# Copying one projection out of PSUM on VectorE instead of ScalarE, in 29 of 128 steps of a bidirectional Mamba block

## The chip, the cores and the metric

One Trainium2 chip, all eight cores. Each core computes one of the eight sequences of the batch with the same program; no core talks to another. The time is that of the device in microseconds, of the slowest core.

## What is computed

The input is x of shape (8, 2048, 1024). Per sequence: a layer norm gives xn; two Mamba blocks run over xn, one forwards and one backwards in time; their outputs are joined and projected; a feed-forward net with ternary weights gives a gate; the result is x + s * silu(ffn(xn)). The part that matters here:

```python
xz = x @ win.T
u, z = jnp.split(xz, 2, axis=-1)
u = silu(causal_conv4(u) + bconv)          # 4 taps along time, one filter per channel
dbc = u @ wx.T                             # -> dt (64), B (16), C (16)
delta = softplus(dt @ wdt.T + bdt)
h_t = exp(delta_t * A) * h_(t-1) + (delta_t * u_t) * B_t      # 16 states per channel
y_t = sum_n h_t[n] * C_t[n] + u_t * Dp
out = (y * silu(z)) @ wout.T
```

## The kernel before

**Tiling.** The 2048 inner channels are 16 tiles of 128 (`NET`), the 2048 times 4 chunks of 512 (`TC`). A step `s` is one tile in one chunk of one direction: 2 x 4 x 16 = 128 steps, the first 64 forwards, the others backwards (their scans run over reversed views). `info(s)` gives chunk turn `j = s // 16`, tile, direction. The 16 states of a step are four groups of four (`G = 4 s + g`), and a group is worked on as two halves of two states (1024 columns each). Everything else (casting and quantizing the feed-forward weights, folding the output weights, the feed-forward net itself) is strewn between these steps by a planner (`Plan`), as units of TensorE and their evacuations and sweeps on ScalarE.

**Engines in a step.** There is no automatic ordering: each engine has one program in a fixed order, and they meet at semaphores.
- ScalarE: `decay` (line 1170) makes exp(delta A) of a half by two instructions of 512 columns. Half 0 goes to SBUF (`hb`), half 1 to PSUM banks 2 and 3 (`ps`). Half 1 waits until both scans of the group before have run, since these banks hold one group. `keep_carry` (line 1178) copies the last states of a group for the next chunk; it waits for both scans of that group. Also `silu_u`, `silu_z` (each with a table load ahead or behind), `put_du`, `delta_exp`, `delta_ln`, the evacuations (line 1189, 1192), the sweeps over the weights (lines 1210, 1219, 1228), and `put_u`.
- VectorE: two scans per group (line 1407), of 1024 columns. The first takes the decay from SBUF and the product with B from PSUM banks 0 and 1, the second the decay from PSUM banks 2 and 3. `times_c` (line 1418) multiplies half 1 by C, waits for `keep_carry` of the same group, and runs after the next group's first scan. Once a step `delta_u` (line 1387), `gate` (line 1426, PSUM times SBUF) and, until step 55, `cap` (line 1431).
- GpSimd: `times_b` for half 1 (line 1632), `times_c` for half 0 (line 1656; it waits for VectorE's `times_c` of the same group), and DMAs that cast weights (lines 1594, 1602, 1608, 1689). The cast for the next weight tile (line 1594) waits until the projection that last used the buffer is done.
- TensorE: the product with B of half 0 (line 798), the sum over states (line 840), the projections `u` and `z` (line 711), the convolution (line 741), the planned units (855, 866, 877).
- SyncE issues the other loads and stores.

**The u tile.** The u of a step's tile is computed `LEAD = 19` steps ahead: in step `s` tile `a = s + 19` is projected (from step 3 on, one tile a step). TensorE projects it into bank 5 (`MU`), after the unit between the second and third group; `put_u(a)` copies the raw tile from PSUM into the ring `uraw` (two places) and, unless it is the direction's last chunk, its last three columns in time into `utail`, for the next chunk's convolution; the last of these instructions frees the bank. TensorE then projects z into the same bank, and later convolves `uraw`. `put_u` waits for the projection of `a` and for the convolution of `a - 2`.

**The order around the change**, in step `s` with `G0 = 4 s`. ScalarE (lines 1302 to 1320): `decay(G0+3, 0)`, `keep_carry(G0+1)`, `decay(G0+2, 1)`, an evacuation, a sweep, **`put_u`**, `delta_ln`, `carry_factor`, a sweep, `decay(G0+4, 0)`, `keep_carry(G0+2)`, `decay(G0+3, 1)`. VectorE: `scan(G0+2, 0)`, `cap`, `times_c(G0+1)`, `scan(G0+2, 1)`, `scan(G0+3, 0)`, `times_c(G0+2)`, `scan(G0+3, 1)`.

Of the kernel before, what the change touches and what calls it, by code (L numbers as in the profile page):

```python
# [17 lines left out]
TC = 512  # L18
# [18 lines left out]
def info(s):  # L37
    j, et = divmod(s, NET)
    fwd = j < NCH
    return j, et, fwd, (j if fwd else 2 * NCH - 1 - j), (0 if fwd else 1)  # L40


def u_tiles(s):
    if s < 3:
        return (16 + 2 * s, 17 + 2 * s)
    return (s + LEAD,) if s + LEAD < NSTEP else ()


def coming(s, k):
# [364 lines left out]
def build_program():  # L414
# [37 lines left out]
    with ExitStack() as ctx:  # L452
# [580 lines left out]
        def scalar_program(act):  # L1033
# [16 lines left out]
            def put_u(a):  # L1050
                j, et, fwd, c, half = info(a)
                bk = turn["u", a][0]
                complete(act, "u", a)
                if a >= 2:
                    complete(act, "conv", a - 2)
                op = act.activation(out=ring(uraw, a, 2), in_=bank(bk), func=AF.Copy)
                if j % NCH != NCH - 1:
                    src = bank(bk)[:, TC - 3:TC] if fwd else bank(bk)[:, 0:3]
                    op = act.activation(out=tail_sl(j, et), in_=src, func=AF.Copy)
                op.then_inc(free[bk], 1)  # L1060
# [207 lines left out]
            for s in range(NSTEP):  # L1268
                G0 = s * NG
                us = u_tiles(s)  # L1270
                jd = coming(s, 13)
                more = s + 1 < NSTEP
                keep_carry(G0 - 1)
                decay(G0, 1)
                if s == 0:
                    put_x(6)
                    put_x(7)
                evac(s, "0")
                if s >= 1:
                    evac(s, "silu")  # L1280
                    for a in u_tiles(s - 1):
                        silu_u(a)
                    silu_z(s)
                if s == 1:
                    act.wait_ge(diagB0_done, NG)
                if s in (2, 3):
                    put_x(4 * s)
                    put_x(4 * s + 1)
                decay(G0 + 2, 0)
                keep_carry(G0)  # L1290
                decay(G0 + 1, 1)
                evac(s, "1")
                if s in (2, 3):
                    put_x(4 * s + 2)
                    put_x(4 * s + 3)
                late = s > NSTEP - LEAD
                if s + 2 < NSTEP and not late:
                    delta_exp(s + 2)
                if more:
                    put_du(s + 1)  # L1300
                sweep(s, "1")
                decay(G0 + 3, 0)
                if s in (1, 2):
                    rstd(s + 1)
                keep_carry(G0 + 1)
                decay(G0 + 2, 1)
                evac(s, "1b")
                sweep(s, "1b")
                for a in us:
                    put_u(a)  # L1310
                if jd == 2 * NCH - 1:
                    put_dbc(jd)
                if s + 2 < NSTEP and late:
                    delta_exp(s + 2)
                if s + 2 < NSTEP:
                    delta_ln(s + 2)
                    if carried(s + 2):
                        carry_factor(s + 2)
                sweep(s, "2")
                decay(G0 + 4, 0)  # L1320
                keep_carry(G0 + 2)
                decay(G0 + 3, 1)
                evac(s, "2")
                if jd is not None and jd < 2 * NCH - 1:
                    put_dbc(jd)
                sweep(s, "3")
                decay(G0 + 5, 0)
                sweep(s, "3b")
# [3 lines left out]
        def vector_program(dve):  # L1332
# [77 lines left out]
            def times_c(G):  # L1410
                s, g = divmod(G, NG)
                q = s // NET * NG + g
                if carry_out(s):
                    dve.wait_ge(carry_a, keep_no(G))
                dve.wait_ge(scanned, 2 * G + 2)
                if s % NET == 0:
                    dve.wait_ge(ld_C[q % 5], 16 * (q // 5 + 1))
                dve.tensor_mul(out=hb_half(G, 1), in0=hb_half(G, 1),  # L1418
                               in1=ring5(Csl, q)[:, 1024:2048]).then_inc(c_done, 1)
# [9 lines left out]
            def cap(s):  # L1429
                taken_out(dve, "delta", s)  # L1430
                dve.tensor_scalar(out=spe[:], in0=spe[:], scalar1=math.exp(SPCAP), scalar2=None,
                                  op0=ALU.min).then_inc(capped, 1)

            def out_add(n, bk, h_=0, of=1):
                complete(dve, "outT", n)
                if n < 3 * NKD:
                    dve.wait_ge(ld_gx[n % 3], 32 * (n // 3 + 1))
                else:
                    dve.wait_ge(ld_x[n - 3 * NKD], x_turn(n - 3 * NKD) + 32)
                op = dve.tensor_add(out=out_x(n),  # L1440
                                    in0=bank(bk).bitcast(BF16)[:, h_ * TC:(h_ + 1) * TC],
                                    in1=out_x(n))
                if h_ == of - 1:
                    op.then_inc(free[bk], 1)
# [75 lines left out]
            for s in range(NSTEP):  # L1520
                G0 = s * NG
                scan(G0, 0)
                if s + 1 < NSTEP:
                    delta_u(s + 1)
                if s >= 1:
                    times_c(G0 - 1)
                else:
                    norm(6)
                    norm(7)
                if s in (1, 2):  # L1530
                    stats(4 * s + 4)
                    stats(4 * s + 5)
                scan(G0, 1)
                units(s, 0)
                if s == 0:
                    diag_b0(3)
                if s in (1, 2):
                    stats(4 * s + 6)
                    stats(4 * s + 7)
                    moments(s + 1)  # L1540
                scan(G0 + 1, 0)
                if s >= 1:
                    gate(s - 1)
                times_c(G0)
                total(s, "1")
                scan(G0 + 1, 1)
                units(s, 1)
                scan(G0 + 2, 0)
                if s < NQ:
                    cap(s + 2)  # L1550
                if s in (1, 2):
                    shift(s + 1)
                    norm(4 * s + 4)
                    norm(4 * s + 5)
                times_c(G0 + 1)
                scan(G0 + 2, 1)
                units(s, 2)
                total(s, "2")
                if s in (1, 2):
                    norm(4 * s + 6)  # L1560
                    norm(4 * s + 7)
                scan(G0 + 3, 0)
                times_c(G0 + 2)
                total(s, "3")
                scan(G0 + 3, 1)
                units(s, 3)
                total(s, "3b")
# [592 lines left out]
```

## Time and profile before

| | us |
|---|---|
| median of 3 runs | 2994.04 |
| lowest, highest | 2993.95, 3006.14 |
| the profiled execution | 2997.99 |
| its span on the slowest core (core 3) | 2996.2 |
| spans of the other cores | 2965.9 to 2988.5 |

| engine | busy us | share of the span |
|---|---|---|
| VectorE (DVE) | 2819.6 | 94% |
| ScalarE (ACT) | 2519.3 | 84% |
| TensorE (PE) | 2422.1 | 81% |
| GpSimd (POOL) | 2388.3 | 80% |

A step takes some 21 to 25 us. In a row of the timeline the first number is the start in us, the second the duration, then engine, line, operation, what it writes and reads, and in brackets the idle time of the engine before it with what ended it. Ends of one row and starts of the next overlap by some 0.08 us, since an engine's instructions are pipelined.

### The profile page before, as it was taken

Reading aid. Unit: us, or ns where it says so; the run is one execution under the profiler, and the core shown is the slowest. Engines: PE = TensorE matmul, PEld = TensorE weight load, DVE = VectorE, ACT = ScalarE, POOL = GpSimd, SP = SyncE. Lnnn points to the kernel's source line nnn. Section 1 sums busy time; section 2 is a strip of 40 time slices with the busy share of each in tenths; the row PEclk is TensorE's granted clock in tenths of the full one; section 3 lists DMA queues with packets and bytes.
Section 4 is the critical chain, followed back from the end, with each engine's and each line's share of the span. In section 5 each row is a group of like instructions: output and inputs, shape, how many; then the busy total and the mean of one; then the engine's idle time right before and its main releaser. Section 6 shows DMA issues by size and latency. Waiting matters only on the chain.

```text
span 2996.2 us, 55230 instructions; the slowest of 8 cores (2965.9 to 2996.2 us)
## 1 busy us (share of the span) xinstructions
PE 2422.1 (81%) x14504; PEld 1167.9 (39%) x14504; DVE 2819.6 (94%) x2037; ACT 2519.3 (84%) x4340; POOL 2388.3 (80%) x1770
## 2 busy tenths in 40 slices
PE   6567786888877788788888888888888888788886
PEld 3233343433433333334444444444444434343443
DVE  5899998999989999899999999999999999999996
ACT  3689998999989999888988899889988877666672
POOL 2579887987877888799988788888888888777773
PEclk9778898999998889899999999999999999899997
DMA  9869877777674656533243323522253443635344
GB/s 209 207 148 207 180 148 157 159 166 181 168 187 134 173 163 161 157 110 93 95 111 123 101 85 88 148 91 97 83 131 101 137 129 101 199 123 169 118 142 122
DMA packets 359629, 419.73 MB, mean 140 GB/s; under 512 B 105376, under 2 KB 279840, under 8 KB 347552
## 3 DMA queue, kind: packets, MB, share of 16 engines
q1 hardware_dynamic: 334944, 380.90, 44.8%
q0 software_dynamic: 23376, 34.91, 8.2%
q8 instruction: 129, 2.11, 0.3%
q14 instruction: 172, 1.41, 0.2%
q10 hardware_dynamic: 1008, 0.40, 0.1%
HBM read 381.49 MB, written 77.91 MB: 153 GB/s over the span
## 4 chain that ended last, share of the span: by engine, by line
ACT 27%; PE 25%; issue 15%; DVE 13%; DMA 6%; POOL 6%; SPq 6%; ACTq 1%; DVEq 0%; POOLq 0%
DVE hb L1407 9%; ACT ps L1170 8%; PE ps L711 6%; ACT hb L1170 5%; PE ps L840 4%; PE ps L877 3%; PE ps L866 3%; POOL hb L1656 3%; DVE hb L1418 2%; POOL hb L1632 2%; ACT L1170 2%; PE ps L798 2%; ACT L1069 2%; SPq L1827 2%; ACT uring L1069 2%
## 5 line engine op out<-in xcount | busy, mean ns | idle before, releaser
L1656 POOL TENSOR_TENSOR hb<-hb,Csl 128x1024 bf16<-128x1024 bf16 x512 | 1086.5, 2122 | 393.6 <-DVE hb L1418 368.1
L1407 DVE TENSOR_TENSOR_SCAN hb<-ps,hb 128x1024 bf16<-128x1024 f32 x512 | 1168.3, 2282 | 34.9 <-ACT ps L1170 29.8
L1407 DVE TENSOR_TENSOR_SCAN hb<-hb,ps 128x1024 bf16<-128x1024 bf16 x512 | 1157.3, 2260 | 17.7 <-PE ps L806 15.2
L1632 POOL TENSOR_TENSOR hb<-du,Bsl 128x1024 bf16<-128x1024 bf16 x512 | 1087.3, 2124 | 21.9 <-DMA Bsl<-bc_scr 18.9
L1170 ACT ACTIVATE ps<-delta,A_sb 128x512 f32<-128x512 bf16 x1024 | 661.0, 678 | 93.5 <-DVE hb L1407 93.0
L1170 ACT ACTIVATE hb<-delta,A_sb 128x512 bf16<-128x512 bf16 x1024 | 681.6, 716 | 54.7 <-PE ps L840 52.6
L840 PE MATMUL ps<-hb,ident 128*128 128x512 bf16 x2048 | 555.6, 396 | 204.0 <-POOL hb L1656 200.2
L711 PE MATMUL ps<-xn,win 128*128 128x512 bf16 x1920 | 498.1, 407 | 26.0 <-ACT duT L1104 24.3
L798 PE MATMUL ps<-Bsl,duT 128*128 128x128 bf16 x4096 | 333.2, 228 | 180.0 <-DVE hb L1407 164.0
L1418 DVE TENSOR_TENSOR hb<-hb,Csl 128x1024 bf16<-128x1024 bf16 x512 | 357.2, 698 | 41.6 <-ACT hcar L1178 37.3
L798 PEld LDWEIGHTS ps<-Bsl,duT 128*128 128x128 bf16 x4096 | 262.3, 102 | 320.3 <-issue 287.6
L840 PEld LDWEIGHTS ps<-hb,ident 128*128 128x128 bf16 x2048 | 191.2, 100 | 486.6 <-issue 307.1
L711 PEld LDWEIGHTS ps<-xn,win 128*128 128x128 bf16 x1920 | 190.5, 103 | 279.9 <-issue 103.0
L866 PE MATMUL ps<-xn,slab 128*128 128x512 bf16 x1024 | 249.1, 387 | 46.1 <-ACT big L1192 41.9
L877 PE MATMUL ps<-big,slab 128*128 128x512 bf16 x1024 | 253.6, 392 | 24.1 <-ACT misc L1196 15.1
L1170 ACT ACT_TABLE_LOAD x127 | 162.9, 1283 | 25.3 <-PE ps L840 23.1
L892 PE MATMUL ps<-big,slab 128*128 128x512 bf16 x768 | 180.0, 384 | 2.2 <-DMA big<-y_scr 2.2
L1178 ACT ACTIVATE hcar<-hb 128x4 f32<-128x4 bf16 x384 | 77.5, 202 | 120.3 <-DVE hb L1407 119.4
L1643 POOL TENSOR_TENSOR hb<-hb,acar 128x2 bf16<-128x2 bf16 x384 | 126.4, 329 | 56.2 <-POOL hb L1632 1.7
L866 PEld LDWEIGHTS ps<-xn,slab 128*128 128x128 bf16 x1024 | 92.9, 99 | 144.8 <-issue 57.1
L855 PE MATMUL ps<-big,slab 128*128 128x512 bf16 x512 | 124.1, 386 | 30.8 <-ACT ev L1189 18.9
L877 PEld LDWEIGHTS ps<-big,slab 128*128 128x128 bf16 x1024 | 93.6, 100 | 124.5 <-issue 39.1
(111 smaller groups left out, 2524.4 us busy)
## 6 DMA issues: line engine op xcount, KB each, us to landing
win<-winq SPq DMA_DIRECT2D x208, 256.0 KB, 3.0
arena<-w1t_sl SPq DMA_DIRECT2D x64, 512.0 KB, 7.2
slab<-w1q SPq DMA_DIRECT2D x32, 1024.0 KB, 5.0
arena<-w2t_sl SPq DMA_DIRECT2D x64, 512.0 KB, 5.0
slab<-w2q SPq DMA_DIRECT2D x32, 1024.0 KB, 5.0
slab<-wp_scr SPq DMA_DIRECT2D x24, 1024.0 KB, 5.6
Csl<-bc_scr SPq DMA_DIRECT2D x32, 512.0 KB, 8.1
y_scr<-yb SPq DMA_DIRECT2D x128, 128.0 KB, 1.9
```

What stands on the lines that cost most here:

```text
L711: mm = pe.matmul(out=bank(bk), lhsT=win_sl(i)[:, k * P:(k + 1) * P], rhs=xn_sl(k, c), start=(k == 0), stop=(k == NKD - 1))
L798: mm = pe.matmul(out=ps[:, n * TC + k * P:n * TC + (k + 1) * P], lhsT=ring(duT, s, 2)[:, k * P:(k + 1) * P], rhs=diagB_sl(j, g)[:, i * P:( ...
L840: mm = pe.matmul(out=bank(YB), lhsT=ident[:], rhs=ring(hb_sl(G), n, GN), start=False, stop=(g == NG - 1 and n == GN - 1))
L866: mm = pe.matmul(out=bank(MB), lhsT=slab_sl(i)[:, o:o + P], rhs=xn_sl(k, c), start=(k == 0), stop=(k == NKD - 1))
L877: mm = pe.matmul(out=bank(MB), lhsT=slab_sl(i)[:, ft * P:(ft + 1) * P], rhs=ring(big, ft, NFT), start=(ft == 0), stop=(ft == NFT - 1))
L892: mm = pe.matmul(out=bank(bk), lhsT=slab_sl(i)[:, k * P:(k + 1) * P], rhs=ring(big, k, 32), start=(k == 0), stop=(k == 31))
L1170: act.activation(out=bank(n) if p_ else ring(hb_sl(G), n, GN), in_=ring(delta, s, 3), func=AF.Exp, scale=A_sb[:, col:col + 1]) \
L1407: dve.tensor_tensor_scan(out=h, data0=d0, data1=d1, initial=0.0, op0=ALU.mult, op1=ALU.add).then_inc(scanned, 1)
L1418: dve.tensor_mul(out=hb_half(G, 1), in0=hb_half(G, 1), in1=ring5(Csl, q)[:, 1024:2048]).then_inc(c_done, 1)
L1632: pool.tensor_mul(out=hb_half(G, 1).rearrange("p (n t) -> p n t", n=2), in0=ring(du, s, 2).unsqueeze(1).broadcast_to([P, 2, TC]), in1=bcas ...
L1643: pool.tensor_add(out=o, in0=o, in1=acar_sl(s)[:, a0:a0 + 2]) \
L1656: pool.tensor_mul(out=hb_half(G, 0), in0=hb_half(G, 0), in1=ring5(Csl, q)[:, 0:1024]).then_inc(pc_done, 1)
```

## The change

In the steps 3 to 31, `put_u` leaves ScalarE's program and stands in VectorE's, between `times_c(G0 + 1)` and `scan(G0 + 2, 1)`. It makes the same one or two copies, with the same waits and the same release of the bank. 29 tiles (a = 22 to 50) are concerned; a = 48 to 50 have no copy of the last columns. The first 22 tiles and those from step 32 on stay on ScalarE.

```diff
+def u_by_vector(s):
+
+    return 3 <= s < 2 * NET
...
                 for a in us:
-                    put_u(a)
+                    if not u_by_vector(s):
+                        put_u(a)
...
+            def put_u(a):
+                j, et, fwd, c, half = info(a)
+                bk = turn["u", a][0]
+                complete(dve, "u", a)
+                complete(dve, "conv", a - 2)
+                op = dve.tensor_copy(out=ring(uraw, a, 2), in_=bank(bk))
+                if j % NCH != NCH - 1:
+                    src = bank(bk)[:, TC - 3:TC] if fwd else bank(bk)[:, 0:3]
+                    op = dve.tensor_copy(out=tail_sl(j, et), in_=src)
+                op.then_inc(free[bk], 1)
...
                 times_c(G0 + 1)
+                if u_by_vector(s):
+                    for a in u_tiles(s):
+                        put_u(a)
                 scan(G0 + 2, 1)
```

## Rows read from the trace of the kernel before

**Rows 1.** The page, busy us, share of the span and instructions of each engine
```profile
PE 2422.1 (81%) x14504; PEld 1167.9 (39%) x14504; DVE 2819.6 (94%) x2037; ACT 2519.3 (84%) x4340; POOL 2388.3 (80%) x1770
```
**Rows 2.** Stages: length, busy PE, PEld, DVE, ACT, POOL, granted clock, DMA share, GB/s
```profile
203.20:453.80 250.60, 194.21 (x1076) 90.69 (x1077) 242.06 (x170) 235.39 (x412) 217.19 (x151) 0.90 0.86 179
341.10:362.40 21.30, 17.01 (x105) 8.25 (x104) 21.10 (x16) 21.24 (x37) 17.52 (x13) 1.00 0.77 173
486.50:528.70 42.20, 33.77 (x201) 16.54 (x202) 42.20 (x31) 41.56 (x72) 37.16 (x29) 0.88 0.68 168
528.70:827.40 298.70, 247.69 (x1518) 120.20 (x1516) 278.25 (x197) 295.92 (x521) 253.57 (x209) 0.97 0.73 169
597.60:620.40 22.80, 19.45 (x123) 9.56 (x122) 21.39 (x17) 22.74 (x40) 19.44 (x17) 1.00 0.75 165
```
**Rows 3.** VectorE's groups, 528.7 to 827.4 us: busy, mean ns, idle before, releaser
```profile
L1407 DVE TENSOR_TENSOR_SCAN hb<-ps,hb 128x1024 bf16<-128x1024 f32 x53 | 121.2, 2287 | 11.1 <-ACT ps L1170 10.5 <-issue 0.2
...
L1418 DVE TENSOR_TENSOR hb<-hb,Csl 128x1024 bf16<-128x1024 bf16 x52 | 35.7, 686 | 8.6 <-ACT hcar L1178 8.2 <-DVE hb L1407 0.2
L1426 DVE TENSOR_TENSOR yb<-ps,zb 128x512 bf16<-128x512 f32 x13 | 8.7, 667 | 0.7 <-PE ps L840 0.7
```
**Rows 4.** Timeline of ScalarE in step 23: start, duration, instruction
```profile
658.69 0.59 ACT L1056 ACTIVATE uraw<-ps 128x512 bf16<-128x512 f32 x1
659.16 0.18 ACT L1059 ACTIVATE utail<-ps 128x3 bf16<-128x3 f32 x1
659.21 0.22 ACT L1136 ACTIVATE dt<-spe 128x1 f32<-128x1 bf16 x1
...
662.38 0.21 ACT L1178 ACTIVATE hcar<-hb 128x4 f32<-128x4 bf16 x1
```
**Rows 5.** Timeline of VectorE in step 23
```profile
657.94 0.67 DVE L1418 TENSOR_TENSOR hb<-hb,Csl 128x1024 bf16<-128x1024 bf16 x1
658.54 2.27 DVE L1407 TENSOR_TENSOR_SCAN hb<-ps,hb 128x1024 bf16<-128x1024 f32 x1
```
**Rows 6.** Instructions on uraw, 176.7 to 852.7 us: ScalarE's idle time before them
```profile
  PE ps L711: 6.2, 13
```
**Rows 7.** Timelines of steps 20 and 21: TensorE, VectorE, ScalarE
```profile
584.67 2.51 PE L855 MATMUL ps<-big,slab 128*128 128x512 bf16 x8 [2.09 <-ACT ev L1189]
586.98 3.00 PE L711 MATMUL ps<-xn,win 128*128 128x512 bf16 x8
...
609.75 1.89 PE L711 MATMUL ps<-xn,win 128*128 128x512 bf16 x8
...
589.35 2.28 DVE L1407 TENSOR_TENSOR_SCAN hb<-ps,hb 128x1024 bf16<-128x1024 f32 x1
...
590.13 0.60 ACT L1056 ACTIVATE uraw<-ps 128x512 bf16<-128x512 f32 x1 [0.48 <-PE ps L711]
...
593.84 0.20 ACT L1178 ACTIVATE hcar<-hb 128x4 f32<-128x4 bf16 x1
```
**Rows 8.** A stretch of step 20 by busy time (columns as in rows 2)
```profile
586.00:589.00 3.00, 3.00 (x8) 1.06 (x7) 3.00 (x4) 3.00 (x6) 2.60 (x4) 0.50 0.67 156
```
**Rows 9.** Timelines of step 8: VectorE, GpSimd
```profile
310.78 2.83 DVE L1418 TENSOR_TENSOR hb<-hb,Csl 128x1024 bf16<-128x1024 bf16 x1
...
307.53 0.59 POOL L1594 DMA_DIRECT2D win<-win_sl_f  x1 [2.48 <-PE ps L711]
...
310.93 2.12 POOL L1632 TENSOR_TENSOR hb<-du,Bsl 128x1024 bf16<-128x1024 bf16 x1
```
**Rows 10.** VectorE's products with C in steps 4 to 14 (columns as in rows 3)
```profile
L1418 DVE TENSOR_TENSOR hb<-hb,Csl 128x1024 bf16<-128x1024 bf16 x44 | 38.2, 868 | 3.2 <-ACT hcar L1178 3.1
```
**Rows 11.** Timeline of ScalarE in step 15
```profile
464.56 1.24 ACT L1219 ACTIVATE arena<-arena,cst,gacc 128x1024 f32<-128x1024 f32 x1 [9.15 <-DMA arena<-w1t_sl]
```
**Rows 12.** Timelines of step 23: VectorE's gate, GpSimd's product beside it
```profile
651.36 0.69 DVE L1426 TENSOR_TENSOR yb<-ps,zb 128x512 bf16<-128x512 f32 x1 [0.40 <-PE ps L840]
...
649.79 2.13 POOL L1632 TENSOR_TENSOR hb<-du,Bsl 128x1024 bf16<-128x1024 bf16 x1
```

## The prediction

> **What bounds the kernel now.** I read the page first (busy shares), then the busy time by stage, then VectorE's groups in the stage of interest, and last the timelines of single steps. The page makes VectorE the likely bound: 94% of the span against ScalarE's 84% [rows 1]. That is an average over stages with different limits, and the change touches only steps 3 to 31, from 176.7 us (the first scan of step 3) to 852.7 us (the first scan of step 32). Cut there, the picture splits in two [rows 2].
>
> Steps 16 and 17, and step 10, are VectorE's: 42.20 us busy of 42.20, and 21.10 of 21.30. But in the stage 528.7 to 827.4 us, the thirteen steps 18 to 30, VectorE works 278.25 us of 298.7 and ScalarE 295.92. There a step lasts as long as ScalarE's list of work (22.74 of 22.8 us in step 21), and VectorE's groups say what it waits for: 10.5 us for ScalarE's decays ahead of the second scans and 8.2 us for the carries that ScalarE keeps, ahead of the products with C [rows 3]. So VectorE has 20.4 us to spare there, 1.57 us a step, in gaps that end with ScalarE. Steps 4 to 14 (203.2 to 453.8 us) are mixed: 242.06 us of 250.6 for VectorE, 235.39 for ScalarE.
>
> Two things follow. Work taken from ScalarE in steps 18 to 30 shortens them; work given to VectorE in the steps that it paces lengthens them. The sum is the difference of the two.
>
> **Price of the moved work.** ScalarE loses one 512-column copy a step, 0.59 us long, started when the data wait allows; the next start is 0.47 us later, and that of the 3-column copy (0.18 us long) 0.05 us before its follower [rows 4]. ScalarE is thus relieved of 0.52 us a step (0.48 in steps 29 to 31, which belong to the last chunk and copy no columns). No table load goes or comes: the copies stand between functions that need none beside them.
>
> VectorE's trace has no plain copy out of PSUM. Nearest rows: the gate (one PSUM source, 512 columns, bf16 out) takes 0.667 us [rows 3], and ScalarE's own copy of the tile 0.59 us [rows 4]. These are the two ends, and I take the gate's, as it is VectorE's. Instructions start 0.07 us before the row ahead ends (657.94 + 0.67 against 658.54) [rows 5], so the copy costs the queue 0.59 us. For the 3-column copy there is only ScalarE's, 0.18 us long, 0.05 us in the queue [rows 4]; I take 0.07. Together **0.66 us a step**, between 0.52 (ScalarE's price) and 0.75 (the gate's longest, 0.69 us [rows 12], with nothing overlapped). The Trainium skill (VectorE: DVE Perf Modes, the section on the TRN2 errata) prices VectorE at 120 cycles plus the columns out of PSUM, 632 cycles at 0.96 GHz or 0.66 us as an estimate, and ScalarE at 172 plus the columns at 1.2 GHz, 0.57 us; by it the move costs more than it frees.
>
> The copy also brings waits: for the projection of u (TensorE) and for the convolution two tiles back, long past. Behind the wait on VectorE's queue stand the third group's second scan and everything after it, and ScalarE's next carry and decay wait for that scan. In step 23 the projection is ready: VectorE would reach the copy at 658.54 us, ScalarE's own copy began at 658.69 without a wait [rows 4, 5]. In ten of the 29 steps (8, 11, 13, 20, 22, 26, 27, 28, 30, 31) it ends 0.2 to 0.6 us after VectorE gets there; ScalarE itself waited for it 13 times, 6.2 us in all [rows 6]. Step 20 is the example: eight matmuls take 3.00 us against 1.89 in step 21, VectorE would be free at 589.35, the matmuls end at 589.98 and ScalarE starts at 590.13 [rows 7]. At 586 to 589 us the granted clock is 0.50, the lower level (1.2 GHz) [rows 8]; in step 21 it is 1.00 (2.4 GHz) [rows 2]. TensorE had stood idle 2.09 us before, waiting for a bank that ScalarE empties [rows 7]. So the copy delays the scan by 0.66 us in 19 steps and by up to 1.4 us in ten.
>
> **Steps 3 to 17.** Where VectorE has no gap, the 0.66 us is lost in full: steps 10, 16 and 17, 2.0 us. In steps 4, 6 to 9 and 11 to 13 something hides it. The third group's product with C, 0.68 us elsewhere, is stretched there: 2.83 us in step 8. It starts at 310.78 and ends 0.56 us after GpSimd's product, which runs from 310.93 to 313.05 [rows 9]. GpSimd's place in time is set by its weight cast, which waited 2.48 us for the same projection of u [rows 9], and not by the new copy. So if VectorE comes 0.66 us later (1.4 us with the late projection), it ends at the same time. The stretches of the eight steps are 0.43, 0.95, 0.39, 2.15, 0.99, 1.38, 0.58 and 1.33 us, 8.2 us together (the group's mean is 0.868 us over 44 in steps 4 to 14 and 0.686 in steps 18 to 30, which makes 8.0) [rows 3, 10]; only where they are below the delay is something lost: 0.23, 0.27, 0.1 and 0.1 us (steps 4, 7, 12, 13), 0.7 us. The Trainium skill (SBUF — State Buffer, the section on SBUF's two separate sides) calls this an exclusive pair of ports that GpSimd shares with VectorE's instructions of two SBUF inputs: by it the stretch is a wait that can absorb, and the row's common end speaks for that. Were the stretch the product's own cost, these eight steps would lose 8 x 0.66 = 5.3 us instead of 0.7 and the whole gain would all but vanish. Steps 3, 5 and 14 have small waits for ScalarE beside the copy; I give them 0.1 us together. Step 15 has a stall of 9.15 us in which ScalarE waits for a DMA [rows 11]; it absorbs what step 14 shifts. Sum of the losses: 2.0 + 0.7 + 0.1 = **2.8 us**.
>
> **Steps 18 to 30.** For the gain of 0.52 us to reach the end of a step, the loop VectorE, ScalarE, VectorE must not close: the third group's second scan, now 0.66 us later, has to end before ScalarE's carry. In step 23 the scan ends at 660.81 (658.54 + 2.27), so then 661.47; the carry starts at 662.38, then 661.86 [rows 4, 5]. 0.4 us is left. The next second scan waited for ScalarE, so its gap takes VectorE's extra work. VectorE's load becomes 278.25 + 13 x 0.66 = 286.8 us, ScalarE's wall 298.7 - 13 x 0.52 = 291.9 us: ScalarE stays the bound. Seven steps (18, 19, 21, 23, 24, 25, 29) gain 0.52 us, 3.6 us. In the six with a late projection ScalarE is also rid of its own wait (0.48 us in step 20 [rows 7]), but must wait for the scan: in step 20 that ends at 590.13 + 0.66 + 2.28 = 593.1 us, and the carry began at 593.84, so 0.66 us a step, 4.0 us. Sum of the gains: **7.6 us**. What is late next is VectorE itself, 5 us of the stage away.
>
> **After step 30** nothing changes but the time at which things start. Step 31 and the start of the fifth chunk wait on loads of B and C rows; I let the shift pass.
>
> **The sum** against the profiled execution: 2998.0 us (span 2996.2) + 2.8 - 7.6 = 2993.2 us. That execution lies 4.0 us above the median of the three runs, 2994.04, so the forecast is **2989.2 us**, 0.16% less. A measurement here tells about 0.5% (15 us) from no change: I call this no difference.
>
> **The rivals.**
> 1. *VectorE takes the bound in steps 18 to 30 too.* Place: the loop above. It decides once the delay of the scan passes 1.05 us (0.66 us and the 0.4 us left), and each late projection does that. Then the seven plain steps gain nothing and the late ones lose 0.7 us each: 2.8 + 4.2 = +7 us, **3001 us**; with the full 0.66 us in all of steps 3 to 17 as well, 3008. For it: ten late projections, and the 0.4 us rests on one step. Against it: 20.4 us of gaps [rows 3]. Chance 0.2.
> 2. *GpSimd holds the copy up.* GpSimd's product with C starts about 0.2 us after VectorE's, just when the copy would run, and takes 2.1 us; if the copy has to wait as the product in step 8 does, it costs 2.1 us more. Paced steps pay all of it (15 x 2.1 = 31 us), the thirteen others what passes their gaps (2.76 - 1.57 = 1.2 us each, 15 us): about +46 us, **3040 us**. Against it: the gate at 651.36 us, with one operand in PSUM, lies wholly inside GpSimd's product of 649.79 to 651.92 and takes 0.69 us, its usual time [rows 12]. The Trainium skill (VectorE: DVE Perf Modes, on why PSUM operands drop a tier) says a PSUM source uses only one read port; by that rule this rival doesn't occur. Chance 0.03.
> 3. *The gain is swallowed downstream.* The loads of chunk five hang on the queue of SyncE, not on the engines; then the 7.6 us ends in a longer wait after step 30 and the loss of 2.8 us stays, or that is swallowed too: 0 to +3 us, **2996 us**. For it: ScalarE's stall of 9.15 us in step 15 [rows 11] is of this kind. Chance 0.2.
> 4. *More is gained.* The steps of the mixed stage that wait for ScalarE (5, 8, 9, 11, 13) also win 0.5 us (2.5 us), the late projections give back all of their wait (1 us more), and only steps 10, 16 and 17 lose: 2.0 - 7.6 - 1.0 - 2.5 = -9.1 us, **2985 us**. Chance 0.1.
>
> **How the numbers follow.** Forecast 0.45, rivals 0.2, 0.03, 0.2 and 0.1, the last 0.02 unnamed. The forecast's own width is from the copy's bounds: at 0.52 us a step the losses fall by about 1 us and the gains grow by as much (2987), at 0.75 it is 2991. With the spread of the slowest core's DMA stalls (the runs of before span 12 us) the range that holds eight in ten is **2980 to 3003 us**; it takes in rivals 1, 3 and 4 at their likeliest and leaves out rival 2. Faster by over 0.5% (below 2979): only the far end of rival 4, 0.05. Slower by over 0.5% (above 3009): rival 2 and the end of rival 1, 0.07. Within: 0.88.
>
> **What would show it.** In the changed profile the copy out of PSUM should stand on VectorE with about 0.66 us and x29, and ScalarE's with x99. In steps 18 to 30 the period should fall from 22.76 to about 22.25 us, ScalarE staying busy throughout, and VectorE's idle before the second scans and the products with C should fall from 18.7 us to about 5. Steps 10, 16 and 17 should last 0.66 us longer, step 8 as long as before with its stretched product about 1.4 us shorter. I am wrong if the copy takes over 1 us (rival 2), if VectorE is busy all through steps 18 to 30 (rival 1), or if the first scan of step 31 comes 5 us earlier and the fifth chunk doesn't (rival 3).

## The result and the profile after

| | before | after |
|---|---|---|
| median of 20 runs each, us | 2995.44 | 2986.05 |
| ratio after to before, 95% interval | | 0.9962 [0.9946, 0.9977] |
| profiled execution, its longest span, us | 2997.99, 2996.2 | 2981.45, 2979.6 |

The kernel became 0.38% faster, about 11 us. In some executions of either kernel the cores of one die show a lower granted clock and take some per cent longer, so the medians are of all runs, but the ratios leave such executions out, and the rows for e5 and e8 below use only cores and runs without it. The forecast was 4.8 us, or 0.16%. The time lies in the range and under the 0.5% that I had named, but the interval excludes that nothing changed, and the forecast has less than half of the gain. The sum hides more than that, as the stages show. Each value below is the mean over the eight cores of one profiled execution, measured between the first scans of two steps. "After 30" runs from the first scan of step 31 to the end of the last scan, some 41 us ahead of the kernel's end.

| us | 3 to 9 | 10 to 14 | 15 to 17 | 18 to 30 | after 30 |
|---|---|---|---|---|---|
| before | 161.4 | 112.1 | 71.2 | 300.4 | 2119.2 |
| after | 162.6 | 109.4 | 71.8 | 292.2 | 2117.1 |
| change | +1.2 | -2.6 | +0.6 | -8.2 | -2.1 |
| forecast | +0.6 | +0.9 | +1.3 | -7.6 | 0 |

(The forecast's 2.8 us are here laid to the stages of its steps: 4, 7 and the 0.1 us; 10, 12 and 13; 16 and 17.) Steps 18 to 30 came near the forecast; steps 10 to 14 got shorter where I had them longer. Of the other differences, that of 3 to 9 is just above what code that is the same shows, and those of 15 to 17 and after 30 are within it (below).

The page of the changed kernel, busy us, share of the span and instructions of each engine. VectorE gained 55 instructions and 10.3 us, ScalarE lost 55 and 14.6 us [rows 1]:

```profile
PE 2414.4 (81%) x14504; PEld 1165.2 (39%) x14504; DVE 2829.9 (95%) x2092; ACT 2504.7 (84%) x4285; POOL 2393.0 (80%) x1770
```

The changed kernel by stage (columns as in rows 2; the slowest core, 5): steps 10 to 14, step 10, step 11, steps 16 and 17 with the edges that [rows 2] has, and steps 18 to 30.

```profile
344.60:454.20 109.60, 92.20 (x544) 43.91 (x541) 108.75 (x87) 108.41 (x175) 92.33 (x59) 0.98 0.78 160
344.60:366.40 21.80, 19.02 (x108) 8.87 (x105) 21.80 (x19) 21.52 (x35) 17.46 (x12) 0.92 0.81 172
366.40:388.30 21.90, 18.27 (x110) 8.68 (x109) 21.72 (x19) 21.84 (x36) 18.68 (x13) 1.00 0.70 165
483.00:527.00 44.00, 35.02 (x202) 16.82 (x202) 43.60 (x36) 41.99 (x69) 36.62 (x29) 0.84 0.68 155
527.00:818.90 291.90, 244.23 (x1520) 118.63 (x1521) 286.14 (x221) 288.97 (x496) 253.48 (x208) 0.98 0.69 173
```

The last row is 291.90 us long, VectorE 286.14 us busy (286.8 forecast). The 291.9 us in the prediction were ScalarE's wall alone; with the gains that it then adds up, the stage was forecast at 298.7 - 7.6 = 291.1 us. Step 10 is filled by VectorE, as forecast, and 0.5 us longer than in [rows 2], where I had 0.66.

VectorE's groups in steps 18 to 30 of the changed kernel (columns as in rows 3):

```profile
L1413 DVE TENSOR_TENSOR_SCAN hb<-ps,hb 128x1024 bf16<-128x1024 f32 x53 | 120.9, 2281 | 2.9 <-ACT ps L1175 2.8
L1424 DVE TENSOR_TENSOR hb<-hb,Csl 128x1024 bf16<-128x1024 bf16 x52 | 35.2, 677 | 0.2
L1445 DVE CAST uraw<-ps 128x512 bf16<-128x512 f32 x13 | 8.9, 682 | 1.5 <-PE ps L716 1.5
L1448 DVE CAST utail<-ps 128x3 bf16<-128x3 f32 x11 | 1.6, 150 | 0.0
```

The 10.5 us for decays became 2.8, the 8.2 us for carries nothing, together 2.8 where I expected about 5. New is 1.5 us for the projection of u.

Tiles of the changed kernel, instructions on them over all steps (duration ns min/median/max, first and last start); then VectorE's timeline of step 20:

```profile
L1445 DVE CAST uraw<-ps x29: 677/683/692, 196.6 to 835.3; 128x512 bf16<-128x512 f32 x29
...
L1448 DVE CAST utail<-ps x26: 147/151/155, 197.2 to 766.5; 128x3 bf16<-128x3 f32 x26
```
```profile
585.96 0.68 DVE L1424 TENSOR_TENSOR hb<-hb,Csl 128x1024 bf16<-128x1024 bf16 x1
586.56 0.68 DVE L1445 CAST uraw<-ps 128x512 bf16<-128x512 f32 x1
587.16 0.15 DVE L1448 CAST utail<-ps 128x3 bf16<-128x3 f32 x1
587.23 2.27 DVE L1413 TENSOR_TENSOR_SCAN hb<-ps,hb 128x1024 bf16<-128x1024 f32 x1
```

The copies cost the queue 587.16 - 586.56 = 0.60 and 587.23 - 587.16 = 0.07 us: 0.67 a step, priced at 0.66. By the price in the Trainium skill (VectorE: DVE Perf Modes, the section on the TRN2 errata) the large copy lasts 0.66 us, as an estimate; the trace has 0.683.

The same step on TensorE in the changed kernel (start, duration, the idle time before in brackets). Before, the idle time here was 2.09 us and the eight matmuls then took 2.51 and 3.00 us [rows 7]:

```profile
581.42 1.89 PE L860 MATMUL ps<-big,slab 128*128 128x512 bf16 x8 [1.07 <-ACT ev L1194]
583.14 1.89 PE L716 MATMUL ps<-xn,win 128*128 128x512 bf16 x8
```

The slow matmuls I had taken as given. Here TensorE idles 1.07 us, and its clock does not fall. Over the thirteen steps the mean core idled 2.0 us at this place before and 1.1 after, and it had 6.75 stretches at the lower clock (25.2 us in all) before and 3.4 (11.5 us) after.

### The profile page after: what moved, and what is told of

It is laid out like the page before. It is cut to its first block, busy times and chain, and to the rows that moved or that the text cites. A ratio compares the mean times of both kernels' runs of the same rounds, so it can differ in the third digit from the quotient of the medians.

```text
span 2979.6 us, 55230 instructions; the slowest of 8 cores (2960.9 to 2979.6 us)
## 1 busy us (share of the span) xinstructions
PE 2414.4 (81%) x14504; PEld 1165.2 (39%) x14504; DVE 2829.9 (95%) x2092; ACT 2504.7 (84%) x4285; POOL 2393.0 (80%) x1770
## 4 chain that ended last, share of the span: by engine, by line
ACT 29%; PE 27%; issue 16%; DVE 13%; POOL 7%; DMA 4%; SPq 3%; ACTq 1%; DVEq 0%; POOLq 0%
DVE hb L1413 9%; ACT ps L1175 8%; PE ps L716 7%; PE ps L845 5%; ACT hb L1175 5%; PE ps L871 3%; PE ps L882 3%; POOL hb L1676 3%; POOL hb L1652 3%; DVE hb L1424 2%; ACT L1175 2%; ACT L1074 2%; PE ps L803 2%; ACT uring L1074 2%; PE ps L746 1%
## 5 line engine op out<-in xcount | busy, mean ns | idle before, releaser
L716 PE MATMUL ps<-xn,win 128*128 128x512 bf16 x1920 | 488.4, 401 | 26.5 <-ACT duT L1109 20.4
L1424 DVE TENSOR_TENSOR hb<-hb,Csl 128x1024 bf16<-128x1024 bf16 x512 | 349.6, 683 | 24.3 <-ACT hcar L1183 20.7
```

Of the source, the lines that this page charges most:

```text
L716: mm = pe.matmul(out=bank(bk), lhsT=win_sl(i)[:, k * P:(k + 1) * P], rhs=xn_sl(k, c), start=(k == 0), stop=(k == NKD - 1))
L1424: dve.tensor_mul(out=hb_half(G, 1), in0=hb_half(G, 1), in1=ring5(Csl, q)[:, 1024:2048]).then_inc(c_done, 1)
```

## The experiments

Four questions were open: whether the two ranges of steps act alone, what the clock contributes, which of the two engines pays, and whether the copy's place matters. Stage means as above (e5: its cores 4 to 7 alone, whose values before are 161.2, 111.9, 71.1 and 300.3 us):

| us | 3 to 9 | 10 to 14 | 15 to 17 | 18 to 30 | after 30 | ratio to before [95%] |
|---|---|---|---|---|---|---|
| before | 161.4 | 112.1 | 71.2 | 300.4 | 2119.2 | |
| after | 162.6 | 109.4 | 71.8 | 292.2 | 2117.1 | 0.9962 [0.9946, 0.9977] |
| e1 late steps | 162.3 | 112.1 | 69.3 | 292.0 | 2116.8 | 0.9954 [0.9936, 0.9972] |
| e2 early steps | 162.8 | 109.7 | 71.9 | 299.9 | 2117.1 | 0.9993 [0.9980, 1.0005] |
| e3 filled before | 160.5 | 111.0 | 70.3 | 296.0 | 2115.7 | 0.9975 [0.9959, 0.9990] |
| e4 filled after | 163.2 | 109.4 | 70.8 | 291.8 | 2114.6 | 0.9951 [0.9935, 0.9966] |
| e5 vector only | 161.5 | 111.7 | 72.6 | 298.0 | 2117.0 | 1.0007 [0.9948, 1.0066] |
| e6 scalar less | 159.8 | 109.9 | 70.2 | 293.1 | 2118.3 | 0.9950 [0.9926, 0.9974] |
| e7 copied twice | 165.3 | 113.5 | 74.0 | 298.5 | 2113.5 | 0.9976 [0.9941, 1.0010] |
| e8 behind scan | 166.0 | 109.5 | 73.2 | 291.8 | 2115.8 | none |
| e9 chosen | 161.0 | 110.3 | 70.7 | 291.3 | 2117.6 | 0.9953 [0.9940, 0.9966] |
| e10 wider | 160.6 | 109.4 | 70.7 | 291.7 | 2116.9 | 0.9976 [0.9958, 0.9994] |

Code that is the same gives up to 1 us of difference in 3 to 9 (before 161.4, e1 162.3), 2 us in 15 to 17 (71.2, 69.3), which has the DMA stall of [rows 11], 1.3 us in 3 to 17 together (e9 342.0, e10 340.7), 0.5 us in 18 to 30 (300.4, 299.9) and 5.7 us after 30 (2119.2, e7 2113.5). In 10 to 14 it gives 112.1 twice, but 110.3 and 109.4 in e9 and e10. Differences below these are not read.

### The two ranges apart: e1 and e2

```diff
 def u_by_vector(s):
-    return 3 <= s < 2 * NET
+    return 18 <= s < 31        # e1
+    return 3 <= s < 18         # e2
```

> The change in the steps 18 to 30 alone. Theory of the prediction (P): these thirteen steps are ScalarE's, so they fall by 7.6 us (mean of the cores, from the first scan of step 18 to that of step 31; 8.2 us in the changed kernel), and steps 3 to 17 stay at 344.7 us; whole kernel 0.9973. Theory of the clock (C): the same sum, but only part of it (13 x 0.52 = 6.8 us) is ScalarE's shorter list; with it the time that TensorE stands idle before its unit falls from 2.1 to at most 1.7 us and the stretches at the lower clock from 5 to 9 a core in these steps to 3 or 4. Rival: the gain comes only if the early steps are changed too (the two stages are linked by the planner's DMAs); then under 4 us here.

> The change in the steps 3 to 17 alone. P: VectorE paces them, loss of 2.8 us there (mean of the cores, first scan of step 3 to that of step 18), kernel 1.0009. C: what the changed kernel shows, -0.8 us there, because steps 10 to 14 fall by 2.6 us: TensorE isn't idle for 2.1 us before its unit, keeps the higher clock, the projection of u is in time, GpSimd's cast isn't held up and VectorE's third product with C isn't stretched; kernel 0.9997. Both: steps 18 to 30 stay at 300.4 us.

By stage: e1, core 3, steps 10 to 14 and 18 to 30; then e2, core 5, the same.

```profile
342.30:454.20 111.90, 92.53 (x538) 43.96 (x537) 107.94 (x77) 110.43 (x184) 93.01 (x60) 0.97 0.73 152
524.50:815.90 291.40, 241.72 (x1522) 117.45 (x1521) 285.22 (x221) 289.51 (x497) 253.35 (x208) 0.99 0.76 173
```
```profile
343.20:452.80 109.60, 90.86 (x544) 43.40 (x541) 108.69 (x87) 108.44 (x175) 92.35 (x59) 1.00 0.72 155
524.70:823.80 299.10, 249.72 (x1520) 121.04 (x1521) 279.59 (x197) 295.49 (x520) 253.46 (x209) 0.96 0.68 169
```

The ranges are independent. e1 has the whole gain of 18 to 30 (-8.4 us, after -8.2) and nothing in 10 to 14; e2 the gain in 10 to 14 (-2.4) and nothing later. Both stages thus show up twice. Steps 3 to 17 with the change come to -0.3 us in e2 and -0.8 in the changed kernel: not the +2.8 of the forecast, but no gain either, as unchanged code gave -1.0 there in e1.

### The clock alone: e3 and e4

To the kernel before (e3) and after (e4), five idle matmuls into a bank that is overwritten next fill TensorE's time ahead of the wait, in the product with B of the third group:

```diff
+                if g == 2 and 3 <= s < 2 * NET:
+                    for _ in range(5):
+                        pe.matmul(out=bank(0), lhsT=ident[:], rhs=xn_sl(0, 0), start=True, stop=True)
```

> The kernel before, with five matmuls of 512 columns (1.1 us) of no use on TensorE ahead of the third group's product with B in steps 3 to 31, so that TensorE's idle time before its unit falls from 2.1 to about 1 us while ScalarE and VectorE have the same work as before. C: the lower-clock stretches in steps 18 to 30 fall from 5 to 9 a core to about 3, steps with a late projection shorten from 23.4 to 22.8 us, steps 10 to 13 by 2 us in all; 3 to 6 us less than before, 0.9985. P: the clock is no cause, and a TensorE that isn't the bound gains nothing: 0 us, 1.0000. Rival: the product with B comes 1.1 us later and VectorE's first scan of the third group waits for it: slower, up to 29 x 0.3 us.

> The changed kernel with the same five idle matmuls. C: most of what the clock costs is already gone, the 3 or 4 stretches a core left in steps 18 to 30 may go too: 0 to 2 us less than the changed kernel (0.9955 to 0.9962 of before). P: as the changed kernel, 0.9962. Rival: TensorE gets so full that the projection of u comes later: 1 to 3 us more than the changed kernel.

e3, TensorE's timeline in step 20, core 5:

```profile
573.92 1.24 PE L797 MATMUL ps<-xn,ident 128*128 128x512 bf16 x5 [0.28 <-DVE hb L1411]
...
576.66 1.89 PE L859 MATMUL ps<-big,slab 128*128 128x512 bf16 x8 [1.02 <-ACT ev L1193]
578.38 1.89 PE L711 MATMUL ps<-xn,win 128*128 128x512 bf16 x8
```

The same stages, steps 18 to 30, e3 (core 5) and then e4 (core 7):

```profile
520.60:817.10 296.50, 254.45 (x1590) 125.23 (x1588) 277.68 (x197) 295.73 (x521) 255.05 (x209) 1.00 0.73 171
```
```profile
522.80:814.20 291.40, 254.74 (x1587) 124.09 (x1586) 285.98 (x220) 289.31 (x497) 253.22 (x208) 0.99 0.74 174
```

In e3 the idle time ahead of the unit fell from 2.0 to 0.9 us, no stretch of 18 to 30 was at the lower clock, and a step took 296.0 / 13 = 22.77 us on average, which is the plain step's length before: -4.4 us, with some 65 matmuls more in it. So the slow matmuls and what they make late cost 4.4 us of the stage before, and no copy need move to win that. In e4, where the copy has moved already, the same fill brings 0.4 us, which is within the scatter: the two ways to that gain largely exclude each other. Of the change's 8.2 us, 4.0 are thus what the fill alone would also have brought; with the fill on both sides the moved copy brings 296.0 - 291.8 = 4.2 us. What counts is what a slow stretch makes late, not their number: e4 still has 1.5 of them on the mean core in 18 to 30, e1 1.9, the changed kernel 3.4 and e8 4.1, at 291.8, 292.0, 292.2 and 291.8 us.

### One engine alone: e5 and e6

e5 keeps ScalarE's copies and has VectorE make two of the same lengths as well, of 64 rows, out of another bank into unused rows (695 ns for the large one). Its wdt has 128 rows for that. These copies wait for the decay that the scan behind them needs anyway, not for the projection of u. e6 leaves ScalarE's raw copy of u out altogether, so the convolution there reads old data; a copy of three columns stays and frees the bank, so the relief was expected at 0.48 us a step and not 0.52:

```diff
 # e5, VectorE, ahead of scan(G0 + 2, 1)
+                if 3 <= s < 2 * NET:
+                    dve.wait_ge(exp_ps, 2 * (G0 + 2) + 2)
+                    dve.tensor_copy(out=wdt[RK:P, 0:TC], in_=bank(2)[RK:P, :])
+                    if u_tiles(s)[0] // NET % NCH != NCH - 1:
+                        dve.tensor_copy(out=wdt[RK:P, TC:TC + 3], in_=bank(2)[RK:P, TC - 3:TC])
 # e6, put_u on ScalarE
-                op = act.activation(out=ring(uraw, a, 2), in_=bank(bk), func=AF.Copy)
-                if j % NCH != NCH - 1:
+                if not 22 <= a < 51:
+                    op = act.activation(out=ring(uraw, a, 2), in_=bank(bk), func=AF.Copy)
+                if j % NCH != NCH - 1 or 22 <= a < 51:
```

> The kernel before, where ScalarE keeps its copies and VectorE makes two more of no use (512 and 3 columns out of PSUM bank 2, at the place of the change) in steps 3 to 31: VectorE's side of the change alone, work added and none taken away. P: steps 3 to 17 lose 2.8 us against 344.7, steps 18 to 30 stay at 300.4, since VectorE's gaps hide the copies. C: VectorE's scans move towards ScalarE's evacuation, TensorE's idle time before its unit falls from 2.0 to about 1.4 us and with it the number of lower-clock stretches (6.8 a core in steps 18 to 30), so added work makes these steps shorter, by 1 to 4 us; the bound of that effect is the 4.4 us that the filled kernel gained there.

> The kernel before, where ScalarE leaves out the 512-column copy of the raw u tile in steps 3 to 31 (a 3-column copy stays and frees the bank; the convolution then reads stale data, so part of the computation is missing): ScalarE's side alone, 0.48 us less a step, nothing added to VectorE. P: steps 18 to 30 fall by 13 x 0.48 = 6.2 us and 1 us of waits more, to 293.2; steps 3 to 17 fall by 0 to 3 us. C: TensorE's idle time before its unit stays near 2 us, since ScalarE paces and VectorE follows it, the lower-clock stretches stay at 5 to 8 a core, and the stage falls by 6 us or less, to 294.4 or more: not as low as the changed kernel's 292.2, which has more work to do.

Steps 18 to 30 of e5, core 4, by stage, and two of its VectorE groups there:

```profile
525.40:823.60 298.20, 247.81 (x1521) 119.83 (x1521) 287.84 (x221) 295.21 (x520) 252.12 (x208) 0.97 0.71 171
```
```profile
L1407 DVE TENSOR_TENSOR_SCAN hb<-ps,hb 128x1024 bf16<-128x1024 f32 x53 | 121.2, 2286 | 5.8 <-ACT ps L1170 5.2
L1558 DVE CAST wdt<-ps 64x512 bf16<-64x512 f32 x13 | 9.0, 695 | 0.4
```

VectorE's timeline in step 11 of e5, core 4:

```profile
376.42 0.69 DVE L1418 TENSOR_TENSOR hb<-hb,Csl 128x1024 bf16<-128x1024 bf16 x1
377.14 0.70 DVE L1558 CAST wdt<-ps 64x512 bf16<-64x512 f32 x1
377.76 0.16 DVE L1560 CAST wdt<-ps 64x3 bf16<-64x3 f32 x1
377.93 2.29 DVE L1407 TENSOR_TENSOR_SCAN hb<-ps,hb 128x1024 bf16<-128x1024 f32 x1
```

From the product with C to the scan are 1.51 us; in the changed kernel they are 587.23 - 585.96 = 1.27, without a copy 0.60. The copies of 64 rows cost VectorE's queue 0.91 us a step, not 0.67, so e5 charges VectorE's side by 0.24 us a step too much.

e6, core 3, steps 10 to 14 and 18 to 30:

```profile
337.90:447.20 109.30, 91.45 (x541) 43.90 (x540) 107.78 (x77) 107.97 (x179) 92.41 (x59) 0.98 0.74 157
519.30:812.20 292.90, 247.47 (x1520) 120.52 (x1518) 278.62 (x196) 289.71 (x509) 254.45 (x208) 0.97 0.69 172
```

| change in us | VectorE's side (e5) | ScalarE's side (e6) | both (after) |
|---|---|---|---|
| 3 to 17 | +1.7 | -4.8 | -0.8 |
| of these, 10 to 14 | -0.2 | -2.2 | -2.6 |
| 18 to 30 | -2.3 | -7.3 | -8.2 |

Here is the failed step. In 3 to 17 I had charged VectorE's side and credited ScalarE's with nothing; alone it is worth 4.8 us. The expectation for e6 from the clock, 294.4 us or more in 18 to 30, missed: it came to 293.1, near the 293.2 of the prediction's reading. VectorE's side alone, with its dearer copies, is +1.7 us in 3 to 17, of which +1.5 falls into 15 to 17 and so within the scatter there. In 10 to 14 it is nothing clear, though five times 0.91 us of work came in. In 18 to 30 the added copy even shortens the stage, by 2.3 us (its four cores took 296.8 to 298.5 us; the eight before 298.7 to 302.9). Fewer stretches at the lower clock (5, 6, 4 and 6 on its four cores; the mean of all eight before was 6.75) and a shorter idle time of TensorE (1.5 against 2.0 us) go with it; that these carry all of the 2.3 us was not tested. With ScalarE's side alone this idle time is 1.7 us, with both 1.1. The two sides do not add up (-9.6 against -8.2 us); that both shorten the same idle time is the likely reason.

### How near VectorE is: e7

The changed kernel, with one more copy of 64 rows on VectorE, into the same unused rows:

```diff
+                dve.tensor_copy(out=wdt[RK:P, 0:TC], in_=bank(bk)[RK:P, :])
                 op = dve.tensor_copy(out=ring(uraw, a, 2), in_=bank(bk))
```

> The changed kernel with VectorE's 512-column copy made twice (the first one to an unused place), 0.60 us more a step on VectorE. If VectorE paces the changed kernel in these steps, all of it shows: steps 3 to 17 +9 us against the changed kernel (343.9), steps 18 to 30 at VectorE's load, 278.25 + 13 x 1.27 = 294.8 us or more, 2.6 to 8 us above 292.2. If ScalarE still paces steps 18 to 30, they stay within 1 us of 292.2.

Steps 18 to 30, core 7, by stage:

```profile
532.70:831.50 298.80, 243.28 (x1521) 117.60 (x1521) 294.15 (x233) 290.50 (x497) 253.48 (x208) 0.99 0.70 170
```

VectorE's timeline in step 12:

```profile
402.85 0.69 DVE L1424 TENSOR_TENSOR hb<-hb,Csl 128x1024 bf16<-128x1024 bf16 x1
403.57 0.69 DVE L1445 CAST wdt<-ps 64x512 bf16<-64x512 f32 x1
404.28 0.69 DVE L1446 CAST uraw<-ps 128x512 bf16<-128x512 f32 x1
```

The expectation had 0.60 us for the added copy. It occupies 404.28 - 403.57 = 0.71 us and starts 0.72 us after the product with C where the plain copy starts 0.60 after it (585.96, 586.56): some 0.82 us in all. In 10 to 14 all of it shows (113.5 against 109.4 us, 0.82 a step): there VectorE is the bound after the change. In 18 to 30 the stage grew by 6.3 of 13 x 0.82 = 10.7 us, so VectorE has some 0.3 us a step to spare. It is 294.15 us busy of 298.80, ScalarE only 290.50. The +8.9 us over 3 to 17 (352.8 against 343.9) met the expected 9 by chance.

Without late projections (e3 against e4) a step gained only 22.77 - 291.8 / 13 = 0.32 us, and not 0.52. ScalarE's share of their two rows shows where the rest went: it is busy 295.73 us in e3 and 289.31 in e4, 0.49 us a step less, but its idle time rose from 0.8 to 2.1 us (mean of the cores: 0.8 to 2.7, 0.15 a step). On e4's core the waits that the profile names there are for VectorE, 0.7 us for a scan and 0.2 for `cap`. ScalarE still paces these steps, and VectorE now holds it up a little.

### The copy's place: e8

The copy behind the third group's second scan in VectorE's queue:

```diff
                 times_c(G0 + 1)
+                scan(G0 + 2, 1)
                 if u_by_vector(s):
                     for a in u_tiles(s):
                         put_u(a)
-                scan(G0 + 2, 1)
```

> The changed kernel with VectorE's copies behind the third group's second scan instead of ahead of it: same work, but the scan waits neither for the copies nor for the projection of u. If the order costs something (the wait for u, the loop from the scan over ScalarE's carry), steps 18 to 30 fall by 1 to 2 us below 292.2. If VectorE's load alone counts, both stages stay within 0.7 us of the changed kernel (343.9 and 292.2).

Timelines of the end of step 5 and the first scan of step 6, core 6, VectorE and TensorE:

```profile
244.57 0.15 DVE L1448 CAST utail<-ps 128x3 bf16<-128x3 f32 x1
250.79 2.29 DVE L1413 TENSOR_TENSOR_SCAN hb<-hb,ps 128x1024 bf16<-128x1024 bf16 x1 [1.10 <-PE ps L803]
...
244.86 2.39 PE L716 MATMUL ps<-xn,win 128*128 128x512 bf16 x7 [3.03 <-DVE utail L1448]
```

The median lengths of steps 4 to 7 in e8 are 23.26, 23.27, 24.17 and 22.26 us against 22.08, 22.08, 22.27 and 21.67 after, 4.9 us more. Both expectations missed: nothing fell in 18 to 30, and 3 to 17 did not stay within 0.7 us. The bank is handed back one scan later, so the projection of z waits 3.03 us; the products with B come behind it in TensorE's queue, and VectorE's next scan waits 1.10 us for them. In 18 to 30 the place makes no difference beyond what the stage's values scatter (291.8, after 292.2). So the place ahead of the scan pays in steps 4 to 7, where z follows closely. This one has a single run that counts, 2985.75 us, and no ratio.

### A choice of steps: e9 and e10

e9 moves the copy only where the stages gained and fills TensorE's time; e10 moves it in twelve steps of the third chunk too:

```diff
-    return 3 <= s < 2 * NET
+    return 10 <= s < 15 or 18 <= s < 31                      # e9, fill in 4 <= s < 32
+    return 10 <= s < 15 or 18 <= s < 31 or 34 <= s < 46      # e10, fill in 4 <= s < 48
```

> The change in the steps 10 to 14 and 18 to 30 only, where the comparison with the kernel before showed a gain, with the five idle matmuls of the filled kernels in steps 4 to 31. If the stages are independent, they add up: steps 3 to 17 (344.7 before) lose nothing in 4 to 9 and 15 to 17 and keep -2.6 us of steps 10 to 14 and -1.8 us of steps 8 and 9 in the filled kernel, 340.0 us; steps 18 to 30 291.8 to 292.0. Kernel 13 us below before, 0.9955, and 3 to 4 us below the changed kernel with the fill everywhere. If the phase that one step leaves to the next matters, steps 10 to 14 don't reach 109.4 us after unchanged steps 4 to 9, and the gain over the changed kernel stays under 2 us.

> As e9_chosen, and the same treatment of steps 34 to 45 (268.2 us before, first scan of step 34 to that of step 46): VectorE copies u there too, and the idle matmuls reach to step 47. These steps are ScalarE's as well (21.8 to 22.4 us a step at VectorE's 21.2 to 21.4 busy), with 16 lower-clock stretches a core from step 31 to 47. If the mechanism of steps 18 to 30 is general, they fall by 12 x 0.3 = 4 us to some 264; if VectorE's gaps there (0.5 to 1 us a step) are too small for 0.67 us, they stay within 1 us of 268.2.

Up to step 30 e9 and e10 do the same and have the best stage sums (342.0 + 291.3 and 340.7 + 291.7 us, against 343.9 + 292.2 in the changed kernel). e9's ratio, 0.9953, is near those of e1 and e4 and its interval overlaps that of the changed kernel, so that it beats the latter is not shown; the 3 to 4 us expected over e4 did not appear in the ratio. Nor did steps 10 to 14 reach 109.4 us (110.3), as the expectation had it if the phase that one step leaves to the next matters; but in e10, with the same code there, they did, so this is not settled. In e10 the twelve further steps take 270.45 us, against 268.24 before: copy and idle matmuls together lengthen steps 34 to 45 by 2.2 us, where one expectation had 4 us less and the other no more than 1 us of difference. The ratio is 0.9976, some 7 us worse than e9's; the stages show 2.2 us of this, and the rest stays open (the two intervals touch).

## Why the prediction was right or wrong

**The price** was right: 0.67 us a step in VectorE's queue for 0.66. Rival 2 is out: no copy took over 0.692 us. In step 11 one lies across the start of GpSimd's product (changed kernel; VectorE, then GpSimd):

```profile
380.47 0.69 DVE L1445 CAST uraw<-ps 128x512 bf16<-128x512 f32 x1
...
385.51 0.67 DVE L1424 TENSOR_TENSOR hb<-hb,Csl 128x1024 bf16<-128x1024 bf16 x1
...
380.77 2.12 POOL L1676 TENSOR_TENSOR hb<-hb,Csl 128x1024 bf16<-128x1024 bf16 x1 [0.17 <-DVE hb L1424]
```

**Steps 18 to 30**: total near (-8.2 for -7.6), and so was VectorE's load. The make-up was half right. I credited seven plain steps with 0.52 us and six late ones with 0.66 and held the late projections for a fixed feature of those steps. They were not: they follow from TensorE's idle time, which both halves of the change shorten. e3 prices them at 4.4 us. On the other side, a step without a late projection gained only 0.32 us: ScalarE's list fell by 0.47 us on the mean core, and 0.15 us of waits came in, for VectorE as far as the profile names them. That is rival 1 in small. Its price was wrong, as the late projections that it rested on mostly vanished. The two errors cancelled, so the agreement of the total is in part luck.

**Steps 3 to 17**: +2.8 forecast, -0.8 measured (e2: -0.3), which is no change within the scatter; in 10 to 14 the sign was wrong, +0.9 forecast, -2.6 measured (e2: -2.4). The failed step is that I went through the fifteen steps asking only what hides VectorE's extra work, and never what they could gain: a late projection ended, or ScalarE relieved. Steps 8, 11 and 14, which I had losing next to nothing, became 2.3, 1.8 and 0.9 us shorter (medians over the cores). ScalarE's relief is not needed for that: with VectorE's copies alone (e5) they became 1.8, 1.2 and 0.8 us shorter, with the idle matmuls alone (e3) 1.7, 1.3 and 0.4. For ScalarE's part the rows held a hint: in step 10 ScalarE was busy 21.24 us of 21.30, beside VectorE's 21.10 [rows 2]. In step 11 it was the nearer of the two. Step 11 and steps 10 to 14 of the kernel before, core 3 (columns as in rows 2):

```profile
362.40:386.30 23.90, 19.77 (x111) 9.09 (x109) 22.77 (x17) 23.36 (x39) 18.55 (x13) 0.93 0.60 146
341.10:453.80 112.70, 92.77 (x538) 44.23 (x537) 109.42 (x77) 109.77 (x184) 92.79 (x60) 0.97 0.73 154
```

Over the whole stretch the two engines' loads are 0.35 us apart, and each idles some 3 us of 112.70. In such a stage what is left is decided by waits: in 10 to 14 the fill alone brings -1.1 us (e3) and ScalarE's side alone -2.2 (e6). Rival 4 had named a gain for steps 5, 8, 9, 11 and 13, with a chance of 0.1. It came nearest in size (-9.1 against some -11), but by luck in part: of its five steps only 8 and 11 gained, and steps 4 to 7, which it had lose nothing, lost.

**The stretched products** were read rightly as a wait that absorbs, but their cause was not. I held GpSimd's place as given by its cast and unchanged. TensorE and VectorE/GpSimd in step 11, before:

```profile
372.85 2.31 PE L855 MATMUL ps<-big,slab 128*128 128x512 bf16 x8 [2.11 <-ACT ev L1189]
374.94 3.20 PE L711 MATMUL ps<-xn,win 128*128 128x512 bf16 x8
...
382.09 2.06 DVE L1418 TENSOR_TENSOR hb<-hb,Csl 128x1024 bf16<-128x1024 bf16 x1
...
378.75 0.59 POOL L1594 DMA_DIRECT2D win<-win_sl_f  x1 [2.49 <-PE ps L711]
381.45 2.13 POOL L1632 TENSOR_TENSOR hb<-du,Bsl 128x1024 bf16<-128x1024 bf16 x1
```

and after, where the projection is in time, the cast waits for nothing of TensorE, and the product with C (above, at 385.51) takes 0.67 us:

```profile
375.79 1.89 PE L860 MATMUL ps<-big,slab 128*128 128x512 bf16 x8 [1.09 <-ACT ev L1194]
377.52 1.89 PE L716 MATMUL ps<-xn,win 128*128 128x512 bf16 x8
...
380.01 0.59 POOL L1614 DMA_DIRECT2D win<-win_sl_f  x1 [0.47 <-issue]
382.86 2.12 POOL L1652 TENSOR_TENSOR hb<-du,Bsl 128x1024 bf16<-128x1024 bf16 x1
```

VectorE's products with C in steps 4 to 14 after; [rows 10] had 868 ns:

```profile
L1424 DVE TENSOR_TENSOR hb<-hb,Csl 128x1024 bf16<-128x1024 bf16 x44 | 30.1, 685 | 3.4 <-ACT hcar L1183 3.4
```

The stretch summed over steps 3 to 17 is 7.0 us before, 0.8 after, 0.5 with VectorE's copy alone (e5), 2.9 with the idle matmuls alone (e3) and 6.9 with ScalarE's relief alone (e6). Two things take it away. In steps 4 and 6 it is VectorE coming later, as forecast: GpSimd's product starts as before (16.95 us after the first scan of step 6, median over the cores, both times) and the product with C 0.67 us later. In steps 8 and 11, where the stretch was longest, it is GpSimd coming earlier: in step 11 above its product starts 381.45 - 362.40 = 19.05 us into the step before and 382.86 - 366.40 = 16.46 after, while VectorE's product with C starts earlier too, 19.69 and 19.11. So step 8 did not stay as long, as I had forecast: its median went from 24.12 to 21.83 us. Where there was nothing to absorb, the loss came near the forecast: +0.45, +0.61 and +0.43 us in steps 10, 16 and 17 for 0.66 each (medians over the cores). In steps 4 to 6 it was more, +0.52, +0.41 and +0.51 for 0.23, 0 and 0; step 7 had +0.24 for 0.27.

**After step 30** I let the shift pass, and it did: 2117.1 us for 2119.2. The 2.1 us left, which e1 and e2 have as well (2116.8 and 2117.1), is within what single executions differ by. I attribute it to nothing. Rival 3 is out: the 9 us gained up to step 30 are still there at the end.

## What to carry to other kernels

Before moving work from one engine to another, cut the trace into stages in which the two loads have one order, and in each ask both questions: what hides the added work, and what does the relief release. Where the loads are as near as here (109.42 and 109.77 us), neither engine is "the" bound, and accounting for one alone got the sign wrong. Ask of a slow stretch of TensorE what idle time stands ahead of it: here a change elsewhere shortened that time, and a few idle matmuls did so without moving anything. And when a stand-in instruction is to price another, measure its cost in the queue first: the copies of 64 rows cost 0.2 us a step more than those that they stood for.

## What the hardware showed that I had not expected

- Work added to an engine with gaps made a stage shorter: VectorE's extra copies alone (e5) took steps 18 to 30 from 300.3 to 298.0 us.
- Five matmuls of no use in a step, 1.24 us, ended every fall of the granted clock in steps 18 to 30 of the kernel before (6.75 stretches and 25.2 us on the mean core, to none) and were worth 4.4 us. Added to the changed kernel they left 1.5 stretches and were worth 0.4.
- VectorE's copy of 64 partitions by 512 columns out of PSUM takes 695 ns, that of 128 partitions 683. But in the queue the former costs more than the difference: it starts 0.03 us after the row ahead has ended (403.57 after 403.54), and in e7 the next copy only as it ends (404.28 after 404.26), where the plain copy starts 0.08 us before the row ahead ends (586.56 before 586.64). Why was not tested.
